# Attention loop of a four-layer graph network: head sums inside the v product, spare accumulator columns for shared nodes, and weighed values in two one-pass parts

**Trace summary.** The page is one execution under the profiler, slowest core; times in us unless marked ns, Lnnn a source line. Parts: engine busy times, 40 slices in busy tenths (PEclk is TensorE's granted clock), DMA queues, the critical chain, the costliest instruction groups (busy, mean ns, idle before and its releaser), DMA issues. The chain is left out here.

```text
span 4872.6 us, 98539 instructions
## 1 busy us (share of the span) xinstructions
PE 4159.6 (85%) x22886; PEld 2921.5 (60%) x22886; DVE 3358.7 (69%) x8352; ACT 2346.7 (48%) x5938; POOL 2333.3 (48%) x3265
## 2 busy tenths in 40 slices
PE   4999879699999999999999999999967777777776
PEld 2444534466666666666666666666645666666665
DVE  8999654577777777777777777777753544444454
ACT  3888500366666666666666666666651000000000
POOL 2000000355555555555555555555531777777774
PEclk9999878699999999999999999999985555555555
DMA  2221154577777777777777777777731333333332
GB/s 85 105 105 79 79 223 170 134 159 158 160 158 163 159 161 158 160 159 159 162 159 161 159 159 159 159 162 160 161 79 31 76 75 74 73 76 74 76 75 47
DMA packets 586463, 620.52 MB, mean 127 GB/s; under 512 B 240056, under 2 KB 425976, under 8 KB 582466
## 3 DMA queue, kind: packets, MB, share of 16 engines
q1 hardware_dynamic: 527346, 534.81, 46.2%
q0 software_dynamic: 52288, 81.11, 7.5%
q10 hardware_dynamic: 6736, 3.53, 0.3%
HBM read 565.16 MB, written 53.94 MB: 127 GB/s over the span
## 5 line engine op out<-in xcount | busy, mean ns | idle before, releaser
L1881 POOL DMA_INDIRECT msg_rows<-a_rows,msg_idx x808 | 804.2, 995 | 393.5 <-issue 202.3
L1349 POOL DMA_INDIRECT attn_rows<-x_twice,attn_idx x808 | 813.1, 1006 | 254.2 <-issue 228.6
L1920 PE MATMUL msg_at_dst<-msg_bwin,msg_pick 128*128 128x64 f32 x1616 | 397.5, 428 | 296.5 <-DVE msg_pick L1946 276.4
L1595 DVE TENSOR_TENSOR attn_z<-attn_xt,attn_sh 128x512 f32<-128x512 f32 x808 | 541.5, 691 | 141.5 <-DMA attn_sh<-in_edge_sh 86.2
L1290 ACT CAST attn_z_hi<-attn_z 128x512 fp32r<-128x512 f32 x808 | 497.5, 620 | 270.4 <-DVE attn_z L1595 253.0
L1371 POOL TENSOR_TENSOR acc_den<-acc_den,attn_sums 128x256 f32 x808 | 555.4, 687 | 147.5 <-POOL acc_den L1371 110.6
L1920 PEld LDWEIGHTS msg_at_dst<-msg_bwin,msg_pick 128*128 128x128 f32 x1616 | 359.8, 328 | 376.8 <-DVE msg_pick L1946 352.8
L1600 DVE TENSOR_TENSOR attn_z_lo<-attn_z,attn_z_hi 128x512 fp32r<-128x512 f32 x808 | 554.4, 686 | 0.2
L1859 ACT ACTIVATE msg_msg<-msg_pre 128x256 f32<-128x256 f32 x202 | 84.1, 416 | 965.6 <-DVE msg_pre L1960 965.6
L1366 POOL TENSOR_TENSOR acc_den<-acc_den,attn_et 128x2 f32 x808 | 127.6, 194 | 822.7 <-DVE attn_z_lo L1600 809.0
L1373 POOL MEMSET acc_den<- 128x8320 f32 x1 | 7.0, 7032 | 854.7 <-POOLq L98 854.7
(11 more groups left out here) (320 smaller groups left out, 10092.7 us busy)
## 6 DMA issues: line engine op xcount, KB each, us to landing
attn_sh<-in_edge_sh SPq DMA_DIRECT2D x404, 640.0 KB
attn_qwin<-q_rows SPq DMA_DIRECT2D x808, 64.0 KB
counts<-chunk SPq DMA_DIRECT2D x15, 3100.0 KB, 8.9
chunk_late<-counts SPq DMA_DIRECT2D x15, 3100.0 KB, 10.4
attn_dst<-dst_near SPq DMA_DIRECT2D x202, 128.0 KB, 3.1
attn_feat<-in_edge_feat SPq DMA_DIRECT2D x404, 64.0 KB, 2.8
msg_dst<-dst_near SPq DMA_DIRECT2D x202, 128.0 KB, 2.9
msg_bwin<-b_rows SPq DMA_DIRECT2D x808, 32.0 KB
```

Of the source, the lines that this page charges most:

```text
L1349: pool.indirect_dma_start(rows[p][:, t, :], None, dram["x_twice"], bass.IndirectOffsetOnAxis(ap=idx[p][:, t:t + 1], axis=0)).then_inc(rows ...
L1595: dve.tensor_tensor(z[:, c % 2, :], xt[p][:], sh[p][:, c, :], ALU.mult).then_inc(z_ready, 1)
L1881: pool.indirect_dma_start(rows[p][:, t, :], None, dram["a_rows"], bass.IndirectOffsetOnAxis(ap=idx[p][:, t:t + 1], axis=0)).then_inc(rows_ ...
L1920: mm = nc.tensor.matmul(at_dst[p][:, t * D:(t + 1) * D], pick[p][:, t, :], bwin[p][:, t, :], start=True, stop=True)
```

**Starting point.**

| What | Measured |
|---|---|
| median of three runs | 4857.23 us |
| the profiled execution: its time, its span | 4874.32 us, 4872.6 us |
| TensorE matmul busy | 4159.6 us (85%) |
| VectorE busy | 3358.7 us (69%) |
| ScalarE busy | 2346.7 us (48%) |
| GpSimd busy | 2333.3 us (48%) |
| attention loop, 1900 to 2900 us: TensorE, VectorE, ScalarE, GpSimd busy | 943.92, 772.12, 655.82, 558.64 us |
| the same stretch: granted clock, DMA share | 1.00, 0.73 |
| message loop, 3760 to 4750 us: TensorE, VectorE, GpSimd busy; granted clock | 725.14, 484.93, 750.12 us; 0.50 |

**Task.**

```python
q = (x @ Wq).reshape(n, 8, 16)
wk, wv = mlp2(edge_features, ...), mlp2(edge_features, ...)
k = tensor_product(x[edge_dst], edge_sh, wk, Cqk)   # sum over d and s of x*sh*C, times wk
v = tensor_product(x[edge_dst], edge_sh, wv, Cv)
attn = einsum('ehd,ehd->eh', q[edge_src], k)
amax = segment_max(attn, edge_src)
ex = exp(attn - amax[edge_src])
alpha = ex / (segment_sum(ex, edge_src) + 1e-16)
upd = segment_sum(v * alpha, edge_src).reshape(n, 128) @ W_out
```

**Modification.** The head sums move into the middle of the v product, after two of its four parts. The transposes of the weighed v move behind the query selection and the shift product; on VectorE the scans (`maxima`) now come ahead of the multiplication `vw`. The weighed values `vx` are split into `vx_hi` (ScalarE copy to the one-pass type) and `vx_lo` (VectorE subtraction); the weighted sums become two one-pass products in place of one float32 product, which the hardware runs as two instructions. ScalarE empties the denominators right after the numerators. All streams now use the same columns; only a stream's first column, where its node equals the stream's first node, goes to one of the spare columns at the end of the accumulator, by a table made ahead of the loop. GpSimd adds that column by itself, then 127 columns. The join runs at the end of the loop's own stage and touches three columns; `join_streams` with its copies is gone. The SyncE queue issues the mask of a group behind the harmonics of the next one. Setup loads the stream ends.

```diff
 # ScalarE
+            def weighed_high(g, p):
+                act.wait_ge(vx_ready, g + 1)
+                if not (is_first(g, 0) or is_first(g, 1)):
+                    act.wait_ge(sum_ps, g - 1)
+                nc.scalar.copy(vx_hi[p][:], vx[:]).then_inc(vx_high, 1)
...
                     high(g + 1, q, 0)
                     high(g + 1, q, 1)
+                if back:
+                    weighed_high(g - 1, q)
                 if old:
                     empty_num(g - 2, p)
+                    empty_den(p)
                 if next:
                     high(g + 1, q, 2)
-                if old:
-                    empty_den(p)
-                if next:
                     high(g + 1, q, 3)
 # GpSimd
-                    first_col = sb["acc_den"][:, :, t:][:, :, bass.ds(bases[t], 1)]
+                    first_col = sb["acc_den"][:, :, bass.ds(firsts[t], 1)]
                     factor = et[p][:, P + t:P + t + 1].unsqueeze(1).to_broadcast([P, 2, 1])
                     pool.tensor_tensor(first_col, first_col, factor, ALU.mult).then_inc(added, 1)
+                for t in range(TG):
+                    first_col = sb["acc_den"][:, :, bass.ds(firsts[t], 1)]
+                    pool.tensor_tensor(first_col, first_col, sums[p][:, :, t, 0:1], ALU.add).then_inc(added, 1)
                 for t in range(TG):
...
-                    window = sb["acc_den"][:, :, t:][:, :, bass.ds(bases[t], P)]
-                    pool.tensor_tensor(window, window, sums[p][:, :, t, :], ALU.add).then_inc(added, 1)
+                    window = sb["acc_den"][:, :, 1:][:, :, bass.ds(bases[t], P - 1)]
+                    pool.tensor_tensor(window, window, sums[p][:, :, t, 1:P], ALU.add).then_inc(added, 1)
 # SyncE, in load(g), behind the harmonics of g
+                if not is_first(g, 0):
+                    load_mask(g - 1, 1 - p, first or is_first(g, 2))
...
-                if not first:
-                    sp.wait_ge(topped, g - 1)
-                    sp.sem_inc(sp_go, 1)
-                for t in range(TG):
-                    sp.dma_start(mask[p]...
 # TensorE
-                if front:
-                    split_product(b_v, "L2_Cv", g, p, False).then_inc(v_ps, 1)
+                def head_sums():
                     pe.wait_ge(u_ready, g + 1)
...
                     mm.then_inc(attn_ps, 1)
-                    pe.wait_ge(vw_ready, g + 1)
-                    ...
-                        mm = nc.tensor.transpose(b_hid_vt..., vw[p]..., sb["ident"][:])
-                    mm.then_inc(vt_ps, 1)
+                if front:
+                    split_product(b_v, "L2_Cv", g, p, False, head_sums).then_inc(v_ps, 1)
                 if next:
                     pick_q(*after(g, n, p))
                 if front:
...
                     nc.tensor.matmul(b_attn[:, P:P + TG], sb["alike"][:], spread[:], start=True, stop=True
                                      ).then_inc(et_ps, 1)
+                    pe.wait_ge(vw_ready, g + 1)
+                    ...
+                        mm = nc.tensor.transpose(b_hid_vt..., vw[p]..., sb["ident"][:])
+                    mm.then_inc(vt_ps, 1)
...
-                        nc.tensor.matmul(b_wk_sum[:, t * P:(t + 1) * P], vx[q][:, t, :], onehot[q][:, t, :],
-                                         start=True, stop=True)
+                        nc.tensor.matmul(b_wk_sum[:, t * P:(t + 1) * P], vx_hi[q][:, t, :], onehot[q][:, t, :],
+                                         start=True, stop=False)
+                        nc.tensor.matmul(b_wk_sum[:, t * P:(t + 1) * P], vx_lo[q][:, t, :], onehot[q][:, t, :],
+                                         start=False, stop=True)
 # VectorE
                 if next:
-                    split_most(*after(g, n, p))
+                    split_third(*after(g, n, p))
+                if back:
+                    weighed_low(g - 1, 1 - p)
+                if next:
+                    split_rest(*after(g, n, p))
...
                     dve.tensor_tensor(u[:], b_q[:], u[:], ALU.mult).then_inc(u_ready, 1)
+                if front:
+                    maxima(g, n, p)
                     dve.wait_ge(v_ps, g + 1)
                     dve.wait_ge(w_sb, 2 * g + 2)
                     dve.tensor_tensor(vw[p][:], b_v[:], wv[:], ALU.mult).then_inc(vw_ready, 1)
-                if front:
-                    maxima(g, n, p)
...
+            place_columns()
             run_rounds(dve, first, body)
+            join_streams()
 # program
-        table("acc_out", [P, 2, ACCW])
-        join_streams(nc, dram, sb)
```

More of the change, by code:

```diff
@@ L44 @@
 COLG = 32
[L45 to L48, removed]
+ACCW = NP + TG
 EPS = 1e-5
@@ L70 @@
 assert PADN + P <= NP and PADN >= N and NC * CW == NP and CW <= 512
-assert PIECE * PIECES == NP and ACCW >= N + PIECE + TG and TG * COLG == P and G % 2 == 0
+assert TG * COLG == P and G % 2 == 0
 class Phase:
@@ L140, in setup @@
         stream_first = ph.sb("stream_first", [P, TG])
+        edge_ends = ph.sb("edge_ends", [P, 2, TG, P], I32)
+        ends_f = ph.sb("ends_f", [P, 2, TG])
         head = ph.sb("head", [P, H])
@@ L188, in setup @@
             (line_prev[:], dram["dst_line_before"].rearrange("(p t) -> p t", p=P)),
+            (edge_ends[:, 0].rearrange("p r e -> p (r e)"), dram["dst_line"][0:GE].partition_broadcast(P)),
+            (edge_ends[:, 1].rearrange("p r e -> p (r e)"), dram["dst_line_before"][0:GE].partition_broadcast(P)),
             (sb["x_t"][:], dram["x_t"]),
@@ L406, in _ @@
             dve.tensor_copy(stream_first[:], key_flat[0][:, 0:TG]).then_inc(firsts, 1)
+            dve.tensor_copy(ends_f[:], edge_ends[:, :, :, 0]).then_inc(firsts, 1)
             for k in range(2):
@@ L411, in _ @@
                                   ALU.subtract).then_inc(tables_done, 1)
-            dve.wait_ge(firsts, 1)
+            dve.wait_ge(firsts, 2)
+            dve.tensor_tensor(sb["same"][:, 0, :], ends_f[:, 0, 1:TG], ends_f[:, 1, 1:TG], ALU.is_equal).then_inc(firsts, 1)
+            dve.tensor_tensor(sb["same"][:, 1, :], ends_f[:, 0, 0:TG - 1], ends_f[:, 1, 1:TG], ALU.is_equal
+                              ).then_inc(firsts, 1)
             for k in range(2):
@@ L419, in _ @@
                                       ).then_inc(tables_done, 1)
+            dve.wait_ge(firsts, 4)
+            nc.vector.tensor_scalar(sb["same"][:], sb["same"][:], 1.0, -LOWEST, ALU.subtract, ALU.mult)
             dve.wait_ge(rows_in, 16 * GK * SLOTS)
@@ L965, in layer2 @@
         x = sb["x_rows"]
-        acc, den = sb["acc_out"][:, 0, :], sb["acc_out"][:, 1, :]
+        acc, den = sb["acc_den"][:, 0, :], sb["acc_den"][:, 1, :]
         one_per_head = sb["head_sum"][:, 0:H]
@@ L1167, in attention_loop @@
         (pick_ready, z_ready, low_ready, ran, topped, shifted, fell, spread_out, onehot_ready, kw_ready, u_ready,
-         vw_ready, vx_ready, dve_set) = (
+         vw_ready, vx_ready, vx_low, vx_high, dve_set) = (
             ph.sem(n) for n in ("pick_ready", "z_ready", "low_ready", "ran", "topped", "shifted", "fell", "spread_out",
-                                "onehot_ready", "kw_ready", "u_ready", "vw_ready", "vx_ready", "dve_set"))
+                                "onehot_ready", "kw_ready", "u_ready", "vw_ready", "vx_ready", "vx_low", "vx_high", "dve_set"))
         xt_sb, hid_sb, w_sb, et_sb, sum_sb, high_sb, apart = (
@@ L1175, in attention_loop @@
         added, acc_clear, alike_step = ph.sem("added"), ph.sem("acc_clear"), ph.sem("alike_step")
-        STEPS = 2 * TG
+        placing, placed, step, turned, exped, joined = (
+            ph.sem(n) for n in ("placing", "placed", "step", "turned", "exped", "joined"))
+        R = TG - 1
+        STEPS = 3 * TG
         COPIES = 1 + TG
@@ L1195, in attention_loop @@
         pick = [ph.sb(f"pick{p}", [P, TG, P]) for p in two]
-        onehot = [ph.sb(f"onehot{p}", [P, TG, P]) for p in two]
+        onehot = [ph.sb(f"onehot{p}", [P, TG, P], F32R) for p in two]
+        distance = ph.sb("distance", [P, TG, P])
         u = ph.sb("u", [P, GE])
         vw = [ph.sb(f"vw{p}", [P, GE]) for p in two]
-        vx = [ph.sb(f"vx{p}", [P, TG, HD]) for p in two]
+        vx = ph.sb("vx", [P, TG, HD])
+        vx_hi = [ph.sb(f"vx_hi{p}", [P, TG, HD], F32R) for p in two]
+        vx_lo = [ph.sb(f"vx_lo{p}", [P, TG, HD], F32R) for p in two]
         mask = [ph.sb(f"mask{p}", [P, P + 1], BF16) for p in two]
@@ L1209, in attention_loop @@
         sums = [ph.sb(f"sums{p}", [P, 2, TG, P]) for p in two]
+        columns = ph.sb("columns", [1, G, 2, TG], I32)
+        first_max = ph.sb("first_max", [P, 1])
+        both = ph.sb("both", [P, 2, TG])
+        refs = ph.sb("refs", [P, 2, TG])
+        ref = ph.sb("ref", [P, TG])
+        joint = ph.sb("joint", [P, R])
+        parts = ph.sb("parts", [P, 2, R])
+        factors = ph.sb("factors", [P, 2, R])
+        left = ph.sb("left", [P, 2, R])
         b_xt, b_hid_vt, b_q, b_wk_sum, b_wv_den, b_k, b_v, b_attn = (
@@ L1274, in make_onehot @@
```

(134 more changed lines are left out.)

124 lines of the change are left out of this document (6 added, 118 removed).

**Forecast.** The prediction took TensorE to set the attention loop's pace. From 4857 us it took 150 for the loop and 20 for the join and added 5 for setup: 4692 us, range 4640 to 4785.

**After the run.** The kernel now needs 3.7% less time.

The changed kernel took 4672.56 us (median of four runs, 4666.95 to 4680.2) against 4854.11 us before: 181.5 us less, a ratio of 0.9627 with a 95% interval of 0.9604 to 0.9649. The profiled execution took 4680.2 us, its span 4678.4 us.

A forecast was written before the change was run, and what follows sets the result against it.

The forecast's parts named there:

- TensorE's 0.52 us wait for the weighed values: In the attention loop, before the transposes: 38.7 us in 1000, 0.52 us a group, should vanish.
- its 0.23 us wait for the emptied sums: In the attention loop, before the edge weights: emptying the denominators earlier should take 17.3 us in 1000, 0.23 a group.
- splitting the weighed values into one-pass parts: In the loop's weighted sums, eight matmuls and 1.14 us busy a group: may save TensorE some 0.1 us.
- a quarter of the long matmuls' rate: Part of the strongest way to slower: one-pass matmuls of 128 columns run at this rate; slower overall had 0.05.
- VectorE's extra subtraction: In the loop: 0.69 us more, should fit as 1.85 us of waiting returns; VectorE's chain about 12.0 us a group.
- GpSimd's column additions: In the loop: the extra additions fit in GpSimd's idle time; no size given.
- VectorE as the bound: In the loop, strongest way to slower: with its extra operation, a 13.5 us round ends near 4880 us; slower 0.05.
- 0.1 us of waiting a group: In the loop: leftover waiting allowed on top of 12.5 us, giving 12.6 us a group.
- the new join of the streams behind the loop: Between the last window addition and layer2's first matmul: 28 us shrink to a few, 20 us saved.
- the setup cost: Ahead of the loop: setup's two loads and the column table cost some 5 us.
- The loop's saving: In the attention loop: 0.75 us saved a group in about 200 groups, 150 us.

**Why the prediction was right in its sum and wrong in three of its steps.**

The forecast was 4692 us, 165 us less than before; the kernel took 4672.6 us, 181.5 us less. The main cause is that TensorE, which sets the loop's pace, lost its waits: in 1000 us of the loop they fell from 56.0 us (38.7 + 17.3) to 14.6 us, and the loop from 2709.2 to 2558.4 us. By group the waits fell by 0.56 us (from 56.0 / 75 to 14.6 / 79), of the 0.75 us by which a group became shorter; the rest lies in TensorE's busy time, and no run traces it to one edit. Two separate parts of the change took the waits away. Head sums inside the v product, with scans ahead of the v multiplication, removed the wait before the transposes; putting the old order back into the changed kernel cost 72 us. The earlier issue of the harmonics, which the queue got by sending each mask behind them, gave 82 us when it was the only edit to the old kernel, and undoing it alone in the changed kernel cost 44 us.

- That TensorE's 0.52 us wait for the weighed values, ahead of their transposes, would vanish: right. It went from 38.7 to 0.9 us in 1000.
- That its 0.23 us wait for the emptied sums would go because ScalarE empties the denominators earlier: the wait went, the cause given was wrong. In the old kernel a mask waited in the queue for the scans of an earlier group, and the next group's harmonics stood behind it; their issue came some 10 us ahead of use (2006.35 to 2016.27), and in 41 of 75 groups VectorE waited for them before it formed z, the products of node rows and harmonics. Of TensorE's 39 waits for the emptied sums 38 followed such a late product, 5.0 to 5.1 us behind it. In the changed kernel the harmonics are issued 17.6 us ahead of use (2009.55 to 2027.19). With the mask's place as the only edit to the old kernel both waits were gone, while ScalarE kept its old order. The new order of the head sums, as the only edit, gained only 59 us, as TensorE met the same late harmonics and VectorE's wait for them grew from 30.7 to 71.9 us.
- That splitting the weighed values into one-pass parts would save TensorE about 0.1 us a group, 20 us: wrong. The eight sum matmuls took 1.02 us with the split and 0.99 us as float32, and with the split undone the kernel took 4639.8 us, 33 us less than the whole change. The Trainium skill, page "TensorE: Matmul & The Clock Gate", section "LDWEIGHTS (loading the stationary operand)", counts a weight load by its columns, whatever its rows: 128 columns / 1.2 = about 107 ns. The trace agrees in so far as the one-pass matmuls, each with a load of 128 columns, start some 0.11 us apart (2015.34, 2015.45, 2015.56). Nor did they run at a quarter of the long matmuls' rate, as the prediction feared: 0.11 us for 128 moving columns against 0.23 us for 512 (2017.25 to 2017.48) is about half the rate.
- That VectorE's extra subtraction would fit, and that GpSimd's column additions would fit into its idle time: wrong in the changed kernel, and the term that was left out is the slowing of VectorE and GpSimd beside each other. GpSimd's additions start when VectorE has made z_lo, the rests that rounding z leaves. Between the last z_lo and the next group's first products lie 4.58 us (2009.95 to 2014.53), against 5.63 us with the split undone; and with the column additions GpSimd's row of additions takes 5.42 us (2010.38 to 2015.80), against 4.22 us before (2010.35 to 2014.57). So the last additions run into those products. No run takes the column additions away alone. With GpSimd's window additions cut to one column, which leaves out most of the sums, the subtraction did fit: TensorE was busy 1000 of 1000 us and the kernel took 4578.9 us. So VectorE as the bound, which the prediction named as the strongest way to a slower kernel, did take part of the gain, though far from all.
- That 0.1 us of waiting a group would be left: 14.6 us over 79 groups, 0.18 us.
- That the new join of the streams behind the loop would save 20 us net, and the setup cost 5 us: the join saved 25.4 us. The loop began 1.65 us later, but with the old setup it began at 914.64, 915.59 and 917.19 us in three traces, so no cost of the setup is shown.

The loop's saving, forecast as 150 us and measured as 150.8, agrees by luck, because the misses cancelled: the earlier harmonics gave more than the 0.23 us counted for the emptied sums, and the split and GpSimd's additions took it back. By steps, the loop takes 13.41 us a group before, 13.03 with the mask moved alone, 12.51 with all of the change but the split, 12.67 with the split, and 12.18 with that and the additions cut.

The issue of the harmonics, in the kernel before and in the changed one (their use begins at 2016.27 and 2027.19 us):

```profile
2006.35 1.44 SPq L1413 DMA_DIRECT2D attn_sh<-in_edge_sh  x2
```

```profile
2009.55 1.45 SPq L1464 DMA_DIRECT2D attn_sh<-in_edge_sh  x2
```

How VectorE's products meet the additions is seen in the timeline of the changed kernel:

```profile
2014.53 1.81 DVE L1724 TENSOR_TENSOR attn_z<-attn_xt,attn_sh 128x512 f32<-128x512 f32 x2
```

```profile
2014.90 0.90 POOL L1412 TENSOR_TENSOR acc_den<-acc_den,attn_sums 128x254 f32 x1 [0.26 <-POOL acc_den L1412]
```

and of the kernel without the split:

```profile
2013.22 1.29 DVE L1710 TENSOR_TENSOR attn_z<-attn_xt,attn_sh 128x512 f32<-128x512 f32 x2
```

```profile
2012.63 0.72 POOL L1401 TENSOR_TENSOR acc_den<-acc_den,attn_sums 128x254 f32 x1 [0.26 <-POOL acc_den L1401]
```

The two products take 1.81 us where an addition runs beside them, and 1.29 us where the last addition ends 0.13 us after their start.

**What to carry to other kernels.**

A wait of the pacing engine for a copy on another engine can begin two engines further back, at a load that stands in its queue behind one that waits for something else: look whether the two waits fall into the same groups before crediting a new order of the copies. Splitting a float32 product of 128 moving columns into one-pass parts gave TensorE nothing here, and undoing the split, with its copy and its subtraction, made the kernel 33 us faster. When an edit brings two engines near their bound, look at what the third runs beside them, since an instruction's price is no constant.

**What the runs showed of the hardware that had not been expected.**

VectorE's instructions were slowed by GpSimd's additions selectively. Between the changed kernel, whose additions have 127 columns, and the same kernel with additions of one column, a product z of two SBUF operands took 817 ns instead of 689, the backward scan 542 instead of 424, and the subtraction of 128x1 operands (the fall of the maximum) 446 instead of 215. The products with an operand in PSUM stayed: the forward scan took 480 and 479 ns, the v multiplication 684 and 691. The q*k product, at 692 ns in both, does not run beside the long additions there; in the kernel before it does (2011.06 us, an addition from 2011.17), and took 692 ns too. The z_lo subtractions, of two SBUF operands too, run when no addition does, and stayed at 683 ns. By the counts of the instructions that grew that is 4 x 0.128 + 0.118 + 0.231 = 0.86 us a group on VectorE. GpSimd's additions of 127 columns suffered as well: 740 ns in the changed kernel, 692 ns where the split was undone.

The Trainium skill, page "SBUF — State Buffer", section "Who interferes with whom", says that a VectorE instruction with two SBUF inputs contends with a GpSimd instruction that reads SBUF, and one with at most one SBUF input, outside the two-port modes, does not. The traces agree in the three forms that grew and the three that stayed. One more form grew, from 480 to 544 ns: the comparison that makes the pick matrix, with one tensor in SBUF. It runs beside GpSimd's row gathers, not its additions (at 2008.21 us in the changed kernel, beside a gather from 2007.49 to 2008.51), and why it grew is not shown.

That the 94 us of the shortened additions come from the slowing of VectorE alone is not shown either: shorter additions also release ScalarE's exponentials earlier. ScalarE sat idle 243.3 us in 1000 for the additions in the changed kernel, though VectorE waited only 3.1 us for the exponentials.
